# One graph layer on one core: bias placement, interleaved products, a spread first row, and square roots on another engine

**Profile.** One profiled execution on the slowest core, in us unless ns is written; L12 is line 12 of the kernel. 1 busy time (PEld: TensorE's weight loads), 2 busy tenths in 40 slices (PEclk: granted clock), 3 DMA queues, 4 the chain that ended last, 5 costly groups with the idle time before them and its releaser, 6 DMA issues. The chain is left out here.

```text
span 1134.6 us, 17914 instructions
## 1 busy us (share of the span) xinstructions
PE 1008.7 (89%) x6743; PEld 759.9 (67%) x6743; DVE 849.3 (75%) x1235; ACT 481.6 (42%) x761; POOL 190.8 (17%) x276
## 2 busy tenths in 40 slices
PE   4999899997998898959999997999747999998597
PEld 3766567555566565639999996344317999998363
DVE  3738658265578888389999972599959999993825
ACT  1212212213344445845767673001105666675442
POOL 1000000002122224232112110000221121211241
PEclk9999999997999989979999999899977999999779
DMA  7211101026130100359999973512987999993002
GB/s 233 75 38 29 46 19 37 19 74 229 50 87 13 41 24 30 112 119 221 240 238 206 236 149 89 166 46 75 232 165 187 219 200 193 216 248 78 0 1 90
DMA packets 44112, 135.20 MB, mean 119 GB/s; under 512 B 7034, under 2 KB 12586, under 8 KB 41245
## 3 DMA queue, kind: packets, MB, share of 16 engines
q0 software_dynamic: 15568, 60.01, 26.7%
q1 hardware_dynamic: 25532, 68.60, 19.6%
q10 hardware_dynamic: 2948, 5.76, 1.5%
HBM read 65.89 MB, written 17.26 MB: 73 GB/s over the span
## 5 line engine op out<-in xcount | busy, mean ns | idle before, releaser
L1321 PE MATMUL p_sums<-h,work 125*125 x1400 | 159.2, 276 | 4.8 <-ACT work L1278 4.8
L1321 PEld LDWEIGHTS p_sums<-h,work 125*125 125x125 f32 x1400 | 157.9, 190 | 5.1 <-issue 5.1
L1321 PE MATMUL p_sums<-h,counts_then_work 125*125 x1400 | 157.3, 274 | 0.2 <-ACT counts_then_work L1278 0.2
L1321 PEld LDWEIGHTS p_sums<-h,counts_then_work 125*125 125x125 f32 x1400 | 155.9, 188 | 0.3 <-issue 0.3
L898 ACT ACTIVATE relu_scores<-p_scores 125x500 f32<-125x500 f32 x200 | 103.3, 593 | 110.8 <-PE p_scores L1032 110.8
L1278 ACT ACTIVATE counts_then_work<-counts_then_work,a_src_times_slope 125x1250 f32<-125x1250 f32 x80 | 106.9, 1337 | 68.1 <-DMA counts_then_work<-weights_then_logs 36.2
L1222 DVE SCALAR_TENSOR_TENSOR work<-weights_then_shift_rows,a_src_times_rest 128x1250 f32<-128x1250 f32 x80 | 118.3, 1518 | 16.0 <-POOLq L46 16.0
L955 DVE CUSTOM_DVE_ANT_0 weights_then_logs<-weights_then_logs 125x1250 bf16<-125x1250 f32 x80 | 116.8, 1460 | 17.1 <-DVE largest_a_src L955 7.2
L1278 ACT ACTIVATE work<-work,a_src_times_slope 125x1250 f32<-125x1250 f32 x80 | 104.9, 1336 | 50.4 <-DVE work L1227 36.6
L1222 DVE SCALAR_TENSOR_TENSOR counts_then_work<-weights_then_shift_rows,a_src_times_rest 128x1250 f32<-128x1250 f32 x80 | 118.6, 1515 | 0.1
L1032 PE MATMUL p_scores<-qk 64*125 64x250 f32 x800 | 100.7, 392 | 9.9 <-PEq L50 9.9
(11 more groups left out here) (273 smaller groups left out, 1287.3 us busy)
## 6 DMA issues: line engine op xcount, KB each, us to landing
counts_then_work<-weights_then_logs POOLq DMA_DIRECT2D x48, 625.0 KB, 8.3
weights_then_shift_rows<-shift_rows SPq DMA_DIRECT2D x16, 1250.0 KB, 7.2
work<-weights_then_logs POOLq DMA_DIRECT2D x32, 625.0 KB
weights_then_logs<-a_src_rows SPq DMA_DIRECT2D x8, 625.0 KB, 14.7
counts_then_work<-a_src_rows SPq DMA_DIRECT2D x8, 625.0 KB, 4.6
h_rows<-weights_then_logs SPq DMA_DIRECT2D x10, 451.5 KB
h<-h_rows SPq DMA_DIRECT2D x3, 1128.8 KB
weights_x<-in_L_mix_w_qkv ACTq DMA_DIRECT2D x3, 1024.0 KB, 16.7
```

Of the source, the lines that this page charges most:

```text
L1321: last = pe.matmul(p_o[i][d // PB][0:R, d % PB * OW:(d % PB + 1) * OW], p[j][0:R, d * R:(d + 1) * R], values, start=j == 0 and d % PB == 0 ...
```

**Old kernel.**

| what | us |
|---|---|
| time, median of 3 | 1137.01 |
| profiled execution, own time | 1136.32 |
| its span | 1134.6 |
| TensorE busy | 1008.7 |
| VectorE busy | 849.3 |
| ScalarE busy | 481.6 |
| GpSimd busy | 190.8 |

**Task.**

```python
xn = _layernorm(x)
# two graph-attention layers: leaky_relu(a_src[src] + a_dst[dst]), softmax per target, weighted sum
h = relu(gat_conv(xn, src, dst, W1, att_src1, att_dst1, b1))          # 8 heads x 128
g = log_softmax(gat_conv(h, src, dst, W2, att_src2, att_dst2, b2))    # 8 heads x 64
q, k, v = split(xn @ w_qkv)
attn = relu(q k^T * SCALE) @ v                                        # no softmax
m = _layernorm(attn) * gamma + beta
m = m @ w_out + b_out
x = x + g + m
x = x + moe_ffn(_layernorm(x))       # router, top 2 of 64, one shared gelu FFN, gated
```

**Modification.**

- In `attend` GpSimd adds the bias row to x tile by tile and keeps the sums in DRAM (`mix_dram`); the two last tiles' transposes and variances leave `attend`. The row-maximum calls alternate between two output buffers.
- In `second_scores` the two last tiles' heads come back from DRAM, and their transposes, variances and roots are done there.
- In `second_layer` TensorE spreads the first row of scores over the partitions into PSUM, where VectorE reads it, in place of a broadcast load from DRAM. The products with the output weights stand between the products with W2, two ahead of each tile from the second to the sixth, with three result buffers for four. Each result has one accumulating DMA for two. The turned shift rows come ahead of tile 6, and several loads stand elsewhere in the queue.
- In `residual_and_ffn` the roots of the middle group are taken by VectorE, not GpSimd, and TensorE runs 16 products of zeros ahead of that group.

```diff
 # attend
+            pool.wait_ge(bias_out, 1)
+            for t in range(T + 1):
+                if t < T:
...
+                    pool.dma_start(xb[t % 2], x[t * R:(t + 1) * R, :]).then_inc(x_loaded[t % 2], 16)
+                if t:
...
+                    link(pool.tensor_tensor(xb[i], xb[i], bias, ALU.add))
+                    pool.dma_start(x_bias_dram[(t - 1) * R:t * R, :], xb[i]).then_inc(x_stored[i], 16)
...
-            for t in range(T - 2, T):
-                heads_back(t)
 # second_scores
+            sp.dma_start(heads, heads_dram[T // 2 - 1]).then_inc(heads_loaded, 16)
...
+            for i in range(2):
+                link(dve.bn_stats(stat[:, i, :], p_b[i][:, :]))
+                link(dve.bn_aggr(mv[:, i, :], stat[:, i, :]))
+            root_guess(dve, link, rstd[:, T - 2:T], var_eps[:, T - 2:T], mv[:, :, 1])
 # second_layer, SyncE
+            heads(0)
+            sp.dma_start(WC[:, :, :], wc_dram).then_inc(wc_loaded, 16)
+            sp.dma_start(a_src[1], rows_dram[1:2, :].to_broadcast([128, N])).then_inc(src_loaded[1], 16)
+            heads(1)
+            for step in range(2, STEPS):
+                load(step)
+                heads(step)
+                store(2 * step - 4)
+                store(2 * step - 3)
+            load(STEPS)
+            for t in range(T - 4, T):
+                store(t)
+            load(STEPS + 1)
+            sp.wait_ge(rows_out, 3)
+            sp.dma_start(shift_dram.rearrange("h (q n) -> (h q) n", q=2)[0:2 * LOT], rows).then_inc(rows_stored, 16)
...
+            for h in range(STEPS + 2, H):
                 load(h)
 # second_layer, GpSimd
-                    pool.dma_start(y[i], x[t * R:(t + 1) * R, :], accum_op=ALU.add).then_inc(x_added[i], 16)
-                    pool.dma_start(y[i], bias_dram.to_broadcast([R, D]), accum_op=ALU.add).then_inc(y_biased[i], 16)
+                pool.dma_start(y[t % RING], mix_dram[t * R:(t + 1) * R, :], accum_op=ALU.add).then_inc(x_added[t % RING], 16)
 # second_layer, VectorE and TensorE
+                row = a_src[h % 2][0:R, :] if h else p_row[0:R, 0:N]
+            for b in range(3):
+                c0, c1 = b * BANK, min((b + 1) * BANK, N)
+                last = pe.matmul(p_row[:, c0:c1], ident[0:2 * H, 0:1].to_broadcast([2 * H, 128]), a_src[0][0:2 * H, c0:c1], start=True, stop=True)
             for t in range(T):
+                for m in PRODUCTS_BEFORE.get(t, ()):
+                    product(m)
+                if t == LOT_AT:
+                    pe.wait_ge(cols_ready, 1)
+                    lot_rows(pe, p_r, cols, 0, LOT, ident, CB, rows_done)
...
 # residual_and_ffn
             for m in range(KF):
                 hidden(0, m)
+            keep_warm(BETWEEN)
...
-                if g == 1:
-                    dve.sem_inc(guess_ready, 1)
-                else:
-                    newton(dve, link, rstd[:, t0:t1], var_eps[:, t0:t1], scratch[:, t0:t1])
...
+                newton(dve, link, rstd[:, t0:t1], var_eps[:, t0:t1], scratch[:, t0:t1])
```

More of the change, by code:

```diff
@@ L730, in _, with attend @@
             guarded(dve, flag, program)
-def attend(nc, s, gamma, beta, w_out, b_out, QK, V, CT, weights, arena, ident, identb, rows_dram, mask_dram, oT_dram, wc_dram,
-           bias_dram, h1_dram, pair0, peaks, adcol, as8, as2, shift_dram, shift_rows, rstd, var_eps, scratch):
+def attend(nc, s, x, gamma, beta, w_out, b_out, QK, V, CT, weights, arena, ident, identb, rows_dram, mask_dram, oT_dram, wc_dram,
+           x_bias_dram, h1_dram, pair0, peaks, adcol, as8, as2, shift_dram, shift_rows, rstd, var_eps, scratch):
     T, KC, H, D, N = s.T, s.KC, s.H, s.D, s.N
@@ L775, in attend @@
         bias = weights[0:R, at_w:at_w + D]
+        xb = [weights[0:R, at_w + (1 + i) * D:at_w + (2 + i) * D] for i in range(2)]
         bout = weights[0:1, at_w + 3 * D:at_w + 4 * D]
@@ L780, in attend @@
         cb = last[:, 0:N].rearrange("p (t r) -> p t r", t=T)
-        mk, junk = [last[:, N:2 * N], last[:, 2 * N:3 * N]], last[:, 3 * N:4 * N]
+        mk = [last[:, N:2 * N], last[:, 2 * N:3 * N]]
+        junk = [last[:, 3 * N:4 * N], sb("see_1_junk", [R, N], BF16)[:, :]]
         gcol, bcol = sb("mix_gamma", [128, KC]), sb("mix_beta", [128, KC])
@@ L800, in attend @@
         kept_stored, pair0_loaded = sem("w_centred_stored"), sem("h1_pair0_loaded")
+        x_loaded, x_stored = ([sem(f"x_{n}{i}") for i in range(2)] for n in ("loaded_for_bias", "plus_bias_stored"))
         heads_stored = [sem(f"heads_stored{i}") for i in range(2)]
@@ L1067, in heads_back @@
                     pe.wait_ge(bias_out, 1)
-                elif t < T - 1:
+                else:
                     pe.wait_ge(stats_read, t)
-                else:
-                    pe.wait_ge(shift_rows_out, len(SHIFTS))
                 for p in range(PAIRS):
-                    last = pe.transpose(p_t[0:R, p * 128:(p + 1) * 128], oT[step % 2][:, p, i * R:(i + 1) * R], ident[:, :])
+                    last = pe.transpose(p_y[0:R, p * 128:(p + 1) * 128], oT[step % 2][:, p, i * R:(i + 1) * R], ident[:, :])
                 last.then_inc(back_done, 1)
@@ L1346, in _, with second_scores @@
                         head(u, i, kept)
-def second_scores(nc, s, h1, b1, w2att, hT, ident, adcol, rows, rows_dram, masks, mask_dram):
+def second_scores(nc, s, h1, b1, w2att, hT, ident, adcol, rows, rows_dram, masks, mask_dram,
+                  heads_dram, heads, rstd, var_eps, scratch):
     T, H, N, C1, HC = s.T, s.H, s.N, s.C1, s.HC
@@ L1358, in second_scores @@
         p_t = [[ctx.enter_context(nc.psum_tensor(f"p_h1_T{i}{b}", [128, BANK], F32)) for b in range(3)] for i in range(2)]
-        p_c = ctx.enter_context(nc.psum_tensor("p_att2_columns", [R, T * 2 * H], F32))
+        p_c = ctx.enter_context(nc.psum_tensor("p_att2_columns", [R, BANK], F32))
+        p_b = [p_c, ctx.enter_context(nc.psum_tensor("p_heads_back", [R, BANK], F32))]
+        stat, mv = (ctx.enter_context(nc.sbuf_tensor(f"late_mix_{n}", [R, 2, w], F32)) for n, w in (("stat", 6), ("mean_var", 2)))
+        heads = heads[:, 0:s.KC * 2 * R].rearrange("p (k r) -> p k r", k=s.KC)
         loaded, T_done, T_vec, T_act, row_done, part_out, row_out, col_done, col_out, stored = (s.sems.new(f"second_{n}") for n in (
@@ L1362, in second_scores @@
             "columns_out", "rows_stored"))
-        masks_loaded = s.sems.new("masks_loaded")
+        masks_loaded, heads_loaded, back_done, guess_ready, stats_chain, root_chain = (s.sems.new(f"second_{n}") for n in (
+            "masks_loaded", "heads_loaded", "heads_back", "root_guessed", "stats_chain", "root_chain"))
         block = ctx.enter_context(nc.Block())
@@ L1385, in _ @@
                 last.then_inc(T_done, 1)
+            pe.wait_ge(heads_loaded, 16)
+            for i in range(2):
+                for k in range(s.KC):
+                    last = pe.transpose(p_b[i][:, k * 128:(k + 1) * 128], heads[:, k, i * R:(i + 1) * R], ident[:, :])
+            last.then_inc(back_done, 1)
             pe.wait_ge(T_act, K)
@@ L1396, in _ @@
             last.then_inc(col_done, 1)
+        @block.gpsimd
+        def _(pool):
+            pool.wait_ge(guess_ready, 1)
+            newton(pool, Chain(pool, root_chain), rstd[:, T - 2:T], var_eps[:, T - 2:T], scratch[:, T - 2:T])
         @block.scalar
@@ L1417, in _ @@
                    .then_inc(T_vec, 1)
+            link = Chain(dve, stats_chain)
+            dve.wait_ge(back_done, 1)
+            for i in range(2):
+                link(dve.bn_stats(stat[:, i, :], p_b[i][:, :]))
+                link(dve.bn_aggr(mv[:, i, :], stat[:, i, :]))
+            root_guess(dve, link, rstd[:, T - 2:T], var_eps[:, T - 2:T], mv[:, :, 1])
+            dve.sem_inc(guess_ready, 1)
             for b, (c0, w) in enumerate(CB):
@@ L1443, in second_layer @@
     LOT = H // 2
-    RING = 4
+    RING = 3
+    LOT_AT = 6
+    PRODUCTS_BEFORE = {t: (2 * t - 2, 2 * t - 1) for t in range(1, T // 2 + 1)}
     STEPS = T // 2
@@ L1451, in second_layer @@
         WC = ctx.enter_context(nc.sbuf_tensor("mix_w_centred", [128, KC, D], F32))
-        rows = hT[K - 1][0:H, :]
-        oT = [oT_first] + [hT[i][:, 0:4 * 2 * R].rearrange("p (k r) -> p k r", k=KC) for i in range(STEPS - 1)]
-        y = [hT[STEPS - 1 + i // 2][0:R, i % 2 * D:(i % 2 + 1) * D] for i in range(RING)]
+        rows = rows_room[0:2 * LOT, :]
+        oT = [part[:, 0:KC * 2 * R].rearrange("p (k r) -> p k r", k=KC) for part in (heads_room, room)]
+        at_y = KC * 2 * R
+        y = [y_room] + [room[0:R, at_y + i * D:at_y + (i + 1) * D] for i in range(2)]
         p_h = [ctx.enter_context(nc.psum_tensor(f"p_h2_{i}", [R, BANK], F32)) for i in range(2)]
         p_y = [ctx.enter_context(nc.psum_tensor(f"p_mix_out{i}", [R, BANK], F32)) for i in range(2)]
-        p_r = [ctx.enter_context(nc.psum_tensor(f"p_shift_rows{b}", [128, BANK], F32)) for b in range(3)]
-        src_loaded = [sem(f"a_src2_loaded{i}") for i in range(2)]
```

(111 more changed lines are left out.)

90 lines of the change are left out of this document (32 added, 58 removed).

**After the run.** The edit saved 2.3% of the run time.

The changed kernel takes 1110.96 us (median of 4, 1109.05 to 1113.88) against 1137.14 us for the kernel before on the same chip: a ratio of 0.9773, with a 95% interval of 0.9749 to 0.9796. That is 26 us less. The profiled execution took 1113.88 us, the slowest of the four, with a span of 1112.2 us; against the span before it gains 22.4 us.

The account below looks back on a forecast made before the run. It took VectorE's 80 row maxima to pace `second_layer`, and a chain of waits to count in `residual_and_ffn`. Net gains of about 15, 9 and 1 us (`attend`) sum to 25 us: 1112 us, between 1103 and 1123.

Parts of the forecast that it names:

- Main cause: End of `second_layer`: with products interleaved, most of VectorE's 15.3 us standing still goes; the block nets about 15 us.
- First row: Start of `second_layer`: three small TensorE products, about 2 us, replace a 6.4 us wait for the broadcast load; saves 4 to 5 us.
- Later rows: `second_layer`: loads of the last two rows queue behind stores and weights; VectorE waits some 2 to 6 us for them.
- Middle roots: `residual_and_ffn`: the middle group's roots, moved from GpSimd to VectorE, save 4.4 us on the chain of waits.
- The clock: `residual_and_ffn`: if zeros hold TensorE's clock, logits give back 3.3 us and the first hidden products some 2 us more.
- `attend`: The block loses its tail of two tiles, but the last heads' store must still land: 1 us.
- `second_scores`: The work added to this block should hide under its row products; no size given.
- The slower rival: `second_layer`: SyncE's held queue delivers six later rows about 6.4 us late each, 38 us lost, 1150 us; slower: chance 0.03.

**Why the prediction was right or wrong.**

The forecast was 1112 us with a range of 1103 to 1123; the kernel took 1111.0, against 1137.1 before. That the total is so near is partly luck, as the parts are off in both directions. Between the profiled spans, which lie 22.4 us apart, `second_layer` gave 17.3 us where the forecast had 15, `residual_and_ffn` 5.6 for 9, `attend` 2.8 for 1, and the other blocks together took back 3.3 where it had nothing.

**Main cause: VectorE no longer stands still at the end of `second_layer`. Right.** The forecast took the block's end to be set by the last products, their two accumulating DMAs and their stores, behind VectorE's last maximum, and expected the interleaved products to be done before VectorE. VectorE's idle time there fell from 15.3 to 1.15 us, and the block from 134.9 to 117.6, which is 17.3 of the 22.4 us between the profiled spans. The interleaving is enough: with two adds for each tile and the products interleaved, VectorE stood 1.2 us, and the last store went out 34 us before its work was over. The single add frees the queue earlier: with two adds rows of scores came 3.6 us late, and the block took 122.18 us against 118.42 in kernels of the same sessions that leave it alone. The single add is not shown to be enough. With it, but the products and the queue's order as before, VectorE also stood 1.2 us, but a row that came 6.5 us late had put off the end of its work to the moment when the last store landed; the block took 125.06 us.

**First row: right in kind, too large.** The forecast was 4 to 5 us, with 2 us for the three spreading products. This term was set too low: they took 3.65 us at a granted clock of 0.62, and 4.50 us at 0.50 in another profile. With the load from DRAM put back the block was 2.1 us longer; in the changed kernel's own profile VectorE's wait fell by 3.0 us.

**Later rows: wrong.** The forecast had VectorE wait 2 to 6 us for the last two rows, behind stores and weights in the queue. It waited for none. The loads went out at 799.5 and 806.5 us, and VectorE came to those rows at 806.4 and 820.2.

**Middle roots: right.** 6.9 us of GpSimd's work on the chain became 2.6 us of VectorE's.

**The clock: wrong.** The forecast had the zeros hold TensorE's clock through the middle logits and give back some 5 us in them and the first hidden products. In the changed kernel's profile the granted clock had fallen before the logits (0.79 over the transposes, where TensorE was busy 3.18 us of 5, then 0.50), and they took 6.98 us as before; the first hidden products gave back 0.5 us. In four of the five other kernels with zeros the clock fell only during the logits, which took 5.7 to 5.8 us, but the zeros held up the transposes, so the logits began 2 us later than without zeros. With the zeros left out the logits took 6.98 us, the block 84.2 us and not 81.2 to 81.5, and the loss lay in a second fall of the clock in the last group, which no other profile shows. So nothing shows the 5 us, and whether the zeros are worth the 3 us stays open.

**`attend`: the number near, the reason wrong.** The forecast counted 1 us for the tail and no more; the block became 2.8 us shorter. It missed two effects of about 10 us that oppose each other. Alternating the output of VectorE's maxima between two buffers, so that none waits for the one before, is worth 10.0 us: with one buffer the block lasted 241.3 us and the kernel took 1123.5. GpSimd's ten additions of the bias cost 10.4 us: with them left out the block lasted 220.9 us and the kernel took 1100.7. If these effects add up, about 3 us are left for the tail (an estimate). The step that failed is the reading of `attend` as a block where only the tail counts: TensorE also waits there for masks that VectorE makes, 10.5 us in the changed kernel, 3.1 without the additions and 14.0 with one buffer. So what slows VectorE slows the block. Maxima beside an addition took up to 3.03 us, not 1.46. The Trainium skill, in "SBUF — State Buffer" under "Who interferes with whom", says that a VectorE instruction with two inputs in SBUF contends with a GpSimd instruction that reads SBUF; the trace agrees with it in those maxima.

**The bias in `attend` costs more than it saves.** With it put back into `second_layer` as a second add, that block is 3.8 us longer and `attend` 10.6 us shorter; the kernel took 1105.8 us against 1111.0, though not on the same chip.

**`second_scores`: right.** The forecast had the work added there hide. The block lasted 25.8 us in the changed kernel's profile and 24.5 to 25.1 in the six other kernels with the change, against 24.7 before.

**Left out of the forecast: what came back.** `gat_sums` of the first layer is 3.2 us longer, its code being the same. In all kernels with the change it lasts 199.5 to 201.3 us, against 197.1 in the one profile before. TensorE waited 3.0 us, not 2.0, for a late exponent, and ran slower behind it: 20 product records took 4.1 us, not 2.5, at a granted clock of 0.57 and not 1.00. Why that exponent is late stays open.

**The slower rival** (the six later rows each 6.4 us late, 1150 us) did not come about; a single row was that late, only with the products put last.

**What to carry to other kernels.**

When an engine stands still at the end of a block, look for a way to begin the chain behind it earlier: here the interleaving alone was enough, and the shorter chain bought a queue that was free in time for later loads. A wait that is gone from the end may only have moved: with the products last it was hidden behind a late row, and the block stayed long. Work given to an idle engine is not free: GpSimd's ten additions cost as much as they did because VectorE, beside them, was setting the pace of a block that looks bound by TensorE. Before filling a gap to hold TensorE's clock, look at what the filling delays, and at whether the clock holds through what follows.

**What the runs showed of the hardware.**

A VectorE maximum over two SBUF inputs, 125x1250, takes 1.46 us and up to 3.03 us when a GpSimd addition of 125x512 (1.28 us) runs beside it. The trace shows this as a longer VectorE instruction, not as idle time, so no list of VectorE's waits names it; it shows in the least, median and most of one line.

In the changed kernel TensorE's granted clock was 1.00 (2.4 GHz) over 16 products of zeros, 0.79 over the transposes behind them (TensorE busy 3.18 us of 5) and 0.50 (1.2 GHz) over the logits. In the kernel with two adds it was still 1.00 over the same transposes (busy 2.24 us of 4.40) and 0.62 over the logits. Without the zeros it was 1.00 over the transposes too (busy 2.59 us of 4.50), and 0.50 over the logits. So the clock's fall behind the same products of zeros came at different points in different kernels.
